# Place one-hots ahead of the window table, and row statistics split into three tiles and seven, at the start of a graph layer with mixture of experts

## What was changed

VectorE computes only the minima of the groups, the copy of the edges and the places; then come the one-hots of groups 0 and 1, and only after them the window table (a function now, with the maxima) and the two register loads. A semaphore `s_edge`, set when the edges lie in SBUF, releases ScalarE where `s_win` did; TensorE waits for `s_win` only before it looks for further windows. The statistics of x and the norm are made for tiles 0 to 2 in the old place. Those of tiles 3 to 9 come one at a time after the adds of groups 2 to 8, and their norm after the add of group 9; ScalarE takes their square root in its iteration 8 and waits for the norm before it normalises tile 3.

```diff
+EARLY = 3
 # TensorE
             def count_more():
+                pe.wait_ge(s_win, 1)
...
-            pe.wait_ge(s_win, 1)
             for g in range(NG):
...
 # ScalarE
-            act.wait_ge(s_win, 1)
+            act.wait_ge(s_edge, 1)
             act.wait_ge(s_cst, 3)
             distance(0)
             for g in range(3):
                 distance(g + 1)
                 low_hot(g)
-            act.wait_ge(s_var, 1)
-            A.activation(sd[:, :], ve[:, :], ACT.Sqrt).then_inc(s_sqrt, 1)
+            def first_roots(part, low_, high_):
+                act.wait_ge(s_lnv, part + 1)
+                A.activation(sd[:, low_:high_], ve[:, low_:high_], ACT.Sqrt).then_inc(s_lnr, 1)
+
+            first_roots(0, 0, EARLY)
             act.wait_ge(s_ln, 1)
             normalise(0)
...
+                if g == NT + 1 - EARLY + 1:
+                    first_roots(1, EARLY, NT)
                 if k == 3 and w + 1 < NT:
+                    if w + 1 == EARLY:
+                        act.wait_ge(s_ln, 2)
                     normalise(w + 1)
...
 # VectorE
+            ends_of(0, ALU.min).then_inc(s_w0, 1)
             dve.wait_ge(s_eT, 2)
-            own.mark(V.tensor_copy(edge[:, :], ps[0:EP, 6, 0:3 * ET]))
+            V.tensor_copy(edge[:, :], ps[0:EP, 6, 0:3 * ET]).then_inc(s_edge, 1)
...
+            def windows():
+                own.mark(ends_of(1, ALU.max))
+                own.mark(V.tensor_copy(wtab_f[:, 0, :], wrow[:, 0, :]))
+                own.wait()
...
+                V.tensor_copy(wtab[:, :, :], wtab_f[:, :, :]).then_inc(s_win, 1)
+                dve.wait_ge(s_win, 1)
...
+            def first_stats(w):
+                own.mark(V.bn_stats(stat[:, w, :], xs[:, w, :]))
+
+            def first_norm(part, low_, high_):
+                t = slice(low_, high_)
+                own.wait()
+                for w in range(low_, high_):
+                    own.mark(V.bn_aggr(mv[:, w, :], stat[:, w, :]))
+                own.wait()
+                V.tensor_scalar(ve[:, t], mv[:, t, 1], EPS, None, ALU.add).then_inc(s_lnv, 1)
+                dve.wait_ge(s_lnr, part + 1)
+                own.mark(V.reciprocal(rs[:, t], sd[:, t]))
...
-            first = [first_node(g) for g in range(2)]
             places(0)
             places(1)
+            windows()
+            first = [first_node(g) for g in range(2)]
 
             dve.wait_ge(s_x, 32)
-            for w in range(NT):
-                own.mark(V.bn_stats(stat[:, w, :], xs[:, w, :]))
...
+            for w in range(EARLY):
+                first_stats(w)
+            first_norm(0, 0, EARLY)
...
             for g in range(2, NG):
                 w, k = g // G, g % G
                 add_group(g)
+                if g + 1 in range(EARLY, NT):
+                    first_stats(g + 1)
+                if g == NT - 1:
+                    first_norm(1, EARLY, NT)
```

More of the change, by code:

```diff
@@ L317, in gnn_moe @@
         s_win = sem("windows_known")
+        s_edge = sem("edges_in_rows")
+        s_lnv, s_lnr = sem("first_norm_variance"), sem("first_norm_root")
         s_w0, s_w0b = sem("windows_begin"), sem("windows_spread")
@@ L959, in root @@
                 st = (st1, st2)[j]
-                act.wait_ge(s_var, 2 * w + j + 2)
+                act.wait_ge(s_var, 2 * w + j + 1)
                 A.activation(st[:, 9:10], st[:, 8:9], ACT.Sqrt).then_inc(s_sqrt, 1)
@@ L1182, in _, with ends_of @@
             V.tensor_scalar(tokens(block_f), tokens(block_i), 1.0, None, ALU.add).then_inc(s_ef, 1)
+            def ends_of(j, op):
+                return V.tensor_reduce(wrow[0:1, j, :], ps[0:1, 7, j * ET:(j + 1) * ET].rearrange("p (g t) -> p g t", t=G),
+                                       AX.X, op)
             dve.wait_ge(s_eT, 1)
[L1184 to L1195, removed]
+            ends_of(0, ALU.min).then_inc(s_w0, 1)
             dve.wait_ge(s_eT, 2)
-            own.mark(V.tensor_copy(edge[:, :], ps[0:EP, 6, 0:3 * ET]))
-            own.wait()
-            own.mark(V.tensor_copy(wint[:, :], wrow[:, 1, :]))
+            V.tensor_copy(edge[:, :], ps[0:EP, 6, 0:3 * ET]).then_inc(s_edge, 1)
+            dve.wait_ge(s_edge, 1)
             dve.wait_ge(s_w0b, 1)
@@ L1205, in _ @@
             own.wait()
-            own.mark(V.tensor_single_scalar(wint[:, :], wint[:, :], 6, ALU.arith_shift_right))
             own.mark(V.tensor_tensor(place_f[:, :], away[:, :], edge[:, ET:2 * ET], ALU.add))
@@ L1210, in _ @@
                                             op0=ALU.is_lt, op1=ALU.mult))
-            own.mark(V.tensor_copy(wtab_f[:, 1, :], wint[:, :]))
             own.wait()
[L1213 to L1220, removed]
+            dve.wait_ge(s_cst, 3)
+            def windows():
+                own.mark(ends_of(1, ALU.max))
+                own.mark(V.tensor_copy(wtab_f[:, 0, :], wrow[:, 0, :]))
+                own.wait()
+                own.mark(V.tensor_tensor(wrow[:, 1, :], wrow[:, 1, :], wrow[:, 0, :], ALU.subtract))
+                own.wait()
+                own.mark(V.tensor_copy(wint[:, :], wrow[:, 1, :]))
+                own.wait()
+                own.mark(V.tensor_single_scalar(wint[:, :], wint[:, :], 6, ALU.arith_shift_right))
+                own.wait()
+                own.mark(V.tensor_copy(wtab_f[:, 1, :], wint[:, :]))
+                own.wait()
+                dve.wait_ge(s_cst, 13)
+                own.mark(V.tensor_tensor_scan(wtab_f[:, 2, :], zrow1[:, 0:NG], wtab_f[:, 1, :], 0.0, ALU.add, ALU.add))
+                own.wait()
+                own.mark(V.tensor_copy(wtab_f[:, 3, :], wtab_f[:, 2, :]))
+                own.mark(V.tensor_tensor(wtab_f[:, 2, :], wtab_f[:, 2, :], wtab_f[:, 1, :], ALU.subtract))
+                own.wait()
+                V.tensor_copy(wtab[:, :, :], wtab_f[:, :, :]).then_inc(s_win, 1)
+                dve.wait_ge(s_win, 1)
             def places(g):
@@ L1295, in z_low @@
                                 ALU.subtract).then_inc(s_zl, 1)
-            first = [first_node(g) for g in range(2)]
+            def first_stats(w):
+                own.mark(V.bn_stats(stat[:, w, :], xs[:, w, :]))
+            def first_norm(part, low_, high_):
+                t = slice(low_, high_)
+                own.wait()
+                for w in range(low_, high_):
+                    own.mark(V.bn_aggr(mv[:, w, :], stat[:, w, :]))
+                own.wait()
+                V.tensor_scalar(ve[:, t], mv[:, t, 1], EPS, None, ALU.add).then_inc(s_lnv, 1)
+                dve.wait_ge(s_lnr, part + 1)
+                own.mark(V.reciprocal(rs[:, t], sd[:, t]))
+                own.wait()
+                own.mark(V.tensor_tensor(rq[:, t], rs[:, t], rs[:, t], ALU.mult))
+                own.wait()
+                own.mark(V.tensor_tensor(rq[:, t], rq[:, t], ve[:, t], ALU.mult))
+                own.wait()
+                own.mark(V.tensor_scalar(rq[:, t], rq[:, t], -0.5, 1.5, ALU.mult, ALU.add))
+                own.wait()
+                own.mark(V.tensor_tensor(rs[:, t], rs[:, t], rq[:, t], ALU.mult))
+                own.wait()
+                V.scalar_tensor_tensor(out=shift[:, t], in0=mv[:, t, 0], scalar=-1.0, in1=rs[:, t], op0=ALU.mult, op1=ALU.mult
+                                       ).then_inc(s_ln, 1)
@@ L1321, in _ @@
-            V.scalar_tensor_tensor(out=shift[:, :], in0=mv[:, :, 0], scalar=-1.0, in1=rs[:, :], op0=ALU.mult, op1=ALU.mult
-                                   ).then_inc(s_ln, 1)
+            for w in range(EARLY):
+                first_stats(w)
+            first_norm(0, 0, EARLY)
             own.mark(V.tensor_scalar(valid[:, :], tok_f[:, :], float(N), None, ALU.is_lt))
@@ L1396, in tile @@
                 dve.wait_ge(s_h, w + 1)
-                norm(st1, h0[:, :], 2 * w + 2)
+                norm(st1, h0[:, :], 2 * w + 1)
                 own.mark(V.scalar_tensor_tensor(out=h1[:, :], in0=h0[:, :], scalar=st1[:, 6:7], in1=gamma_b[:, :],
@@ L1403, in tile @@
                 own.wait()
-                norm(st2, xrow, 2 * w + 3)
+                norm(st2, xrow, 2 * w + 2)
                 if w:
```

## The program it belongs to

```python
deg = jnp.maximum(segment_sum(ones, dst, 1250), 1.0)              # 20000 edges, 1250 nodes
def gnn(x, src, dst, deg, W_self, W_neigh, bias, gamma, beta):     # x: layer norm of the rows, 1250 x 512
    h_self = einsum('nd,od->no', x, W_self)
    neigh = segment_sum(x[src], dst, 1250) / deg[:, None]
    h = h_self + einsum('nd,od->no', neigh, W_neigh) + bias
    return layernorm(h) * gamma + beta
x = x + gnn(_layernorm(x), src, dst, deg, ...)
x = x + ffn(_layernorm(x))      # 64 experts, top 6 of a softmax router, and 2 shared experts
```

## The kernel as it stood

| what | value |
|---|---|
| time, median of three | 828.0 us (827.37 to 831.85) |
| the profiled execution | 825.51 us, span 823.8 us |
| granted TensorE clock, mean of the span | 0.972 |
| PE busy | 744.3 us (90%) |
| PEld busy | 593.2 us (72%) |
| DVE busy | 626.6 us (76%) |
| ACT busy | 551.0 us (67%) |
| POOL busy | 299.3 us (36%) |
| HBM traffic | 214 GB/s over the span |

### Its profile

How to read it: one execution, slowest core, us unless ns; L and a number is a source line. 1 busy time by engine, 2 the same in 40 slices (tenths; PEclk the granted TensorE clock), 3 DMA queues, 4 the chain that set the end, 5 groups by cost and what they waited for, 6 DMA issues and landing times.

```text
span 823.8 us, 15395 instructions
## 1 busy us (share of the span) xinstructions
PE 744.3 (90%) x3719; PEld 593.2 (72%) x3720; DVE 626.6 (76%) x1333; ACT 551.0 (67%) x978; POOL 299.3 (36%) x206
## 2 busy tenths in 40 slices
PE   3699999988989999799999999999999999999960
PEld 2477777777777667687778888887888878888750
DVE  7989997688887886568887776779766796777820
ACT  7888873555434566568786766778676786767830
POOL 1000000000000000338666655757755666756530
PEclk9599999999999999999999999999999999999995
DMA  8000009211136001479999998999998998899636
GB/s 288 1 0 1 2 12 224 73 66 63 52 105 279 27 26 45 144 196 312 339 326 313 302 319 217 254 314 338 325 276 213 285 345 267 266 321 270 180 39 128
DMA packets 56290, 155.50 MB, mean 189 GB/s; under 512 B 12943, under 2 KB 13071, under 8 KB 55408
## 3 DMA queue, kind: packets, MB, share of 16 engines
q1 hardware_dynamic: 34224, 117.94, 39.0%
q0 software_dynamic: 22016, 37.00, 22.0%
HBM read 141.39 MB, written 35.10 MB: 214 GB/s over the span
## 4 chain that ended last, share of the span: by engine, by line
PE 52%; issue 20%; DVE 16%; DMA 4%; ACT 3%; DVEq 2%; POOL 1%; ACTq 1%; POOLq 0%
PE ps L789 38%; PE ps L609 8%; DVE w_lo L1599 4%; DMA xs<-beta 4%; PE ps L782 3%; PE ps L802 1%; DVE st L1374 1%; DVEq L100 1%; ACT w_hi L1066 1%; PE ps L657 1%; DVE xs L1401 1%; DVE zone L1398 1%; DVE zone L1394 1%; PE ps L597 1%; DVE mask L1473 1%
## 5 line engine op out<-in xcount | busy, mean ns | idle before, releaser
L1599 DVE TENSOR_TENSOR w_lo<-wbufs,w_hi 128x1024 fp32r<-128x1024 f32 x192 | 229.1, 1221 | 8.6 <-issue 3.0
L482 POOL DMA_INDIRECT xn<-t_rows,tokidx x91 | 130.5, 1434 | 260.2 <-DVE tokidx L1541 206.1
L1066 ACT ACTIVATE w_hi<-wbufs 128x1024 fp32r<-128x1024 f32 x192 | 190.4, 1075 | 2.8 <-PE ps L609 1.7
L789 PE MATMUL ps<-w_hi,xt_hi 128*128 128x512 f32 x364 | 148.4, 408 | 11.0 <-DVE w_lo L1599 10.3
L789 PE MATMUL ps<-w_hi,xt_lo 128*128 128x512 f32 x364 | 142.2, 391 | 0.0
L789 PE MATMUL ps<-w_lo,xt_hi 128*128 128x512 f32 x364 | 142.1, 390 | 0.0
L486 POOL DMA_INDIRECT out<-t_t,tokidx x49 | 89.6, 1829 | 69.7 <-ACT t_t L1087 45.3
L1087 ACT ACTIVATE t_t<-ps,kept 128x512 f32<-128x512 f32 x91 | 62.7, 689 | 64.6 <-PE ps L789 64.0
L1605 DVE TENSOR_TENSOR xt_lo<-ps,xt_hi 128x512 fp32r<-128x512 f32 x91 | 62.0, 688 | 54.6 <-ACT xt_hi L1071 54.5
L486 POOL DMA_INDIRECT odd_sums<-t_t,tokidx x42 | 72.2, 1718 | 58.7 <-issue 41.0
L789 PEld LDWEIGHTS ps<-w_hi,xt_hi 128*128 128x128 f32 x364 | 68.3, 188 | 29.8 <-DVE w_lo L1599 13.5
(11 more groups left out here) (230 smaller groups left out, 1353.6 us busy)
## 6 DMA issues: line engine op xcount, KB each, us to landing
wbufs<-expert_w SPq DMA_DIRECT2D x64, 1536.0 KB, 10.1
xs<-beta POOLq DMA_DIRECT2D x1, 2560.0 KB, 29.0
t_rows<-zone SPq DMA_DIRECT2D x10, 256.0 KB, 2.0
out<-xs SPq DMA_DIRECT2D x10, 256.0 KB, 2.3
odd_sums<-xs SPq DMA_DIRECT2D x10, 256.0 KB, 2.0
out<-odd_sums POOLq DMA_DIRECT2D x1, 2560.0 KB, 15.2
xs<-x SPq DMA_DIRECT2D x1, 2304.0 KB
zone<-shared_gu SPq DMA_DIRECT2D x1, 2048.0 KB, 12.5
```

The costliest lines, as they stand in the source:

```text
L482: g.indirect_dma_start(gx[h][e % U], None, t_dram, listed(e, h), bounds_check=N - 1, oob_is_err=False).then_inc(done, 16)
L789: m = T.matmul(ps[:, bank, :], a[i][:, c, :], b[j][:, column + c * D:column + (c + 1) * D], start=(c == 0 and p == 0), stop=(c == chunks - ...
L1066: A.activation(w_hi[s % 2][:, cols], wbuf[s][:, cols], ACT.Copy).then_inc(e_wh, 1)
L1599: V.tensor_tensor(w_lo[s % 2][:, cols], wbuf[s][:, cols], w_hi[s % 2][:, cols].bitcast(F32), ALU.subtract).then_inc(e_wd if part == 2 else ...
```

## On the chip

Run time stayed within half a per cent, up by 0.3%.

The change made the kernel slower by a little: 829.39 us against 826.80 us (medians of 22 executions each), a ratio of 1.003 with a 95% interval of 1.0016 to 1.0044. So the stages are compared here by the trace, and the whole by the medians.

The account below looks back on a forecast made before the run. VectorE was taken to bound the opening until 22.76 us, TensorE the count from 36 us. Gain 3 us and loss 2.9 us sum to about zero; forecast 827.5 us, 0.5 us below before, between 824.0 and 831.0 us.

Parts of the forecast that it names:

- The gain of the opening: VectorE's opening: seven of ten statistics leave, 4.2 us, some given back; first normalisation about 3 us earlier.
- the table's steps in a row: VectorE's opening: the table's small operations, no longer interleaved with edges and places, estimated at 1 us more.
- the earlier start of ScalarE and of the first products: Opening: ScalarE and first counts begin 2 us earlier, which buys nothing; they wait for VectorE's adds behind the norm.
- the subtraction: Count: 6.7 us added to VectorE, less 2.0 and 0.8 us free, less about 1 us hidden; loss 2.9 us.
- the 6.7 us that come back to VectorE: Count: 4.2 us of statistics in groups 2 to 8, plus 2.5 us for the second norm at group 9.
- about 1 us hidden by one-hots built ahead: Count: of 3.9 us reaching TensorE, about 1 us of late sums can hide behind one-hots built ahead.
- The rival: Group 9: ScalarE's root wait delays the transposed high part, TensorE stalls twice; 832.5 us; slower by over 0.5% given 0.07.
- a delay of this stage reaches the end: Count: delay or lead reaches the end, as the last tile's normalisation releases the DMA of beta, 4% of the chain.

Follow-up runs that it names:

- the new order alone: Kernel before with one-hots ahead of the table as in the change, but all ten statistics and one norm ahead of the adds; 827.95 us, ratio 1.0022.

## Review

### Why the prediction was wrong

**The main cause of the measured outcome.** The kernel became 2.6 us slower, 829.39 against 826.80 us, where no change and 0.5 us less were forecast. The cause is the place of the second norm, that of tiles 3 to 9, in VectorE's program. It stands ahead of a small piece for which TensorE waits: the low part of z, the projection with the neighbour weights, which must be taken out of its PSUM bank before the next projection can go there. TensorE stood 3.28 us, and its clock then ran at the lower level for some 6 us. With this norm moved behind that piece, and nothing else changed, the DMA that ends the count was issued at 119.97 instead of 125.29 us; 1.29 of these 5.32 us came from a clock that happened to rise earlier in that execution, ahead of group 9, so the norm's place is worth about 4.0 us. The time fell to 826.11 us, that of before (826.24 us); the change ran beside it at 833.17 us.

**The gain of the opening was right.** The prediction had the first normalisation 3 us earlier; it came 3.67 us earlier. It had 1 us more for the table's steps in a row: with the new order alone the normalisation came 1.04 us later. It held the earlier start of ScalarE and of the first products for worthless: with the new order alone the time was 827.95 us, not under before. It put the second norm at 2.5 us of VectorE: 2.27 us (from 50.42 to 52.69 us).

**The step that failed is the subtraction.** The prediction took the 6.7 us that come back to VectorE, subtracted its free time in two stretches (2.0 and 0.8 us) and about 1 us hidden by one-hots built ahead, and let 2.9 us reach TensorE. The count lost 9.4 us instead: from 3.67 us ahead to 5.73 us behind. Of these, 3.25 us went before the second norm, 3.37 us at the wait for z's low part, and 2.78 us behind it at the lower clock. The subtraction treats VectorE's queue as if its pieces could be exchanged. The norm came as one block in front of the piece that was needed next, and VectorE's free time in the rest of the stretch could not help: z's low part started at 54.35 instead of 51.39 us. Buffers ahead did not hide it either, because TensorE waited for the bank of z and not for one-hots.

**What went before the norm.** The lead was 3.67 us at the first normalisation, 2.00 us at the projection of tile 0 (33.41 against 35.41 us) and 0.42 us at that of tile 1 (46.14 against 46.56 us). The first statistics came back where VectorE had no free time to subtract: the kernel before kept it busy for all of 25 to 36 us, ahead of the stretches from which the free time was read. And 0.96 us was the clock: the projection of tile 0 started earlier, but ran longer at the lower level, so that the same matmuls took 4.23 instead of 3.27 us.

**A term was missing: the clock.** The prediction counted each wait once. In the change TensorE's granted clock was 1.00 up to the wait and 0.60 in the window from 57 to 62 us, a mixture of its two levels, 1.2 and 2.4 GHz; the lag behind before grew from 2.95 us at the end of the wait (55.08 against 52.13 us) to 5.73 us at the projection of tile 2 (62.84 against 57.11 us), and stayed there. With 13 extra matmuls in the wait the clock stayed at 1.00, and the DMA of beta was issued at 121.93 us, 2.94 us before the change beside it (124.87 us), though the wait ended within 0.08 us of the same moment. So the wait of 3.3 us cost nearly twice its length. The Trainium skill tells in "TensorE: Matmul & The Clock Gate", under "HAM oscillation — how this bites in real kernels", of a loop in which the wait for a DMA between two bursts of matmuls makes the next burst start at the lower clock. The trace here agrees, for a wait on VectorE: 0.63 instead of 0.39 us for a matmul of 512 columns.

**The rival had the wrong engine.** The prediction's way to a slower end, put at 832.5 us without a working, was ScalarE, which waits for the second root and would bring the transposed high part late. ScalarE did stand 2.78 us at that root, but the transposed high part was only 0.15 us late (51.34 against 51.19 us), and TensorE did not wait for it; it waited for VectorE. ScalarE takes that root in its iteration 9, behind its one-hots of group 12, and not in iteration 8 as the description of the change has it.

**The number came near by luck.** The forecast of 827.5 us is 1.9 us from the measured 829.39 us, though the count ended 5.71 us late instead of level with before. The prediction held that a delay of this stage reaches the end; the time rose by 2.6 us in one set of executions and by 6.9 us in another, so how much of the delay reaches the end is not shown. Also, the forecast was taken off a median of three, 828.0 us; over more executions the kernel before took 826.8 us.

**What is not settled.** In the profiles the count's delay of 5.7 us is 5.1 us at the first tile of the second half (153.72 against 148.63 us) and 3.55 us at the first gather of the experts (331.10 against 327.55 us). Between those two points the profile of before took 178.9 us and each of the five others 177.4 us; before showed a clock of 0.91 from 240 to 260 us. There is one profile of before, so whether its executions commonly lose these 1.5 us is open. So is why the medians differed by 2.6 us in one set of executions and by 6.9 us in another: the delay of the count, 5.71 and 5.29 us in the two profiles, explains neither number, and from the first gather of the experts to the end the two profiles of the change differ by 4.8 us.

### What to carry to other kernels

When work is moved into a stage that another engine binds, do not subtract free time from added time; write down in order what the queue holds between the added block and the next result that the binding engine waits for, and put the block behind that result. Read the free time from the stretch into which the work goes. Price a wait of some microseconds in a full stretch of matmuls twice, once for itself and once for the lower clock behind it: here 3.28 us cost some 6 us, while four short waits, 1.88 us together, left the clock at 1.00 in the kernel with the norm behind z's low part. Before a difference between two traces is put down to an edit, compare them ahead of the place that was edited: 1.29 of 5.32 us were there already. Work that starts earlier but is read at the same moment gains nothing: look at what its consumer waits for last.

### What the runs showed that was not expected

Matmuls whose results nobody reads made the kernel faster in the count: 13 of them, 3.24 us busy, brought the end of the count forward by 2.94 us. And a lead in the opening met a limit that had been hidden: in the profiled execution the first add stood 0.68 us for a DMA of small vectors, of which the kernel before showed nothing; in the second profile of the same kernel the vectors were there in time.
